# The order of VectorE's work in one step of a software-pipelined edge pass (graph attention, first and second layer)

**Trace summary.** One profiled execution on the slowest core, in us unless ns is written; L12 is line 12 of the kernel. 1 busy time (PEld: TensorE's weight loads), 2 busy tenths in 40 slices (PEclk: granted clock), 3 DMA queues, 4 the chain that ended last, 5 costly groups with the idle time before them and its releaser, 6 DMA issues. The chain is left out here.

```text
span 6910.7 us, 140586 instructions
## 1 busy us (share of the span) xinstructions
PE 5196.6 (75%) x33770; PEld 4582.4 (66%) x33770; DVE 4695.2 (68%) x15453; ACT 3019.9 (44%) x10216; POOL 4721.7 (68%) x4913
## 2 busy tenths in 40 slices
PE   4888888888886389888888888656677677766652
PEld 3666666776665378787777788556666666666652
DVE  4777877777776456666666666546777777777766
ACT  2444444444443222222222222286666666666642
POOL 4777777777772277777777777307777777777764
PEclk6899999989996566667666666679999999999986
DMA  8544444444443222222222222312222222222220
GB/s 165 151 117 115 116 116 116 116 117 116 116 116 83 79 63 64 63 62 63 64 63 62 65 63 63 84 44 54 54 54 54 54 54 54 54 54 54 54 39 19
DMA packets 334901, 537.80 MB, mean 78 GB/s; under 512 B 105550, under 2 KB 222815, under 8 KB 333393
## 3 DMA queue, kind: packets, MB, share of 16 engines
q0 software_dynamic: 182080, 441.08, 25.4%
q1 hardware_dynamic: 142758, 83.65, 4.6%
q10 hardware_dynamic: 9323, 4.08, 0.3%
HBM read 491.47 MB, written 42.61 MB: 77 GB/s over the span
## 5 line engine op out<-in xcount | busy, mean ns | idle before, releaser
L973 POOL DMA_INDIRECT arena<-rows,slot_src x3232 | 3081.6, 953 | 1027.7 <-issue 959.0
L758 POOL DMA_INDIRECT arena<-msg_rows,slot_src x1624 | 1532.6, 944 | 494.7 <-issue 488.5
L2058 PE MATMUL psum<-arena 128*128 x3248 | 711.5, 303 | 580.5 <-DVE arena L2078 386.2
L1161 ACT ACTIVATE arena<-psum 128x512 f32<-128x512 bf16 x808 | 482.0, 596 | 1493.8 <-PE psum L1015 1477.3
L2058 PEld LDWEIGHTS psum<-arena 128*128 128x128 f32 x3248 | 529.5, 205 | 648.8 <-issue 648.6
L1302 DVE TENSOR_TENSOR arena<-arena,psum 128x290 f32 x1616 | 731.3, 453 | 323.8 <-DVE arena L1302 313.8
L1055 PE MATMUL psum<-arena 128*128 128x145 f32 x3232 | 951.0, 384 | 0.0
L1070 PE MATMUL psum<-arena 128*128 x3232 | 679.1, 340 | 269.9 <-DVE arena L1282 218.7
L1057 PE MATMUL psum<-arena 128*128 128x145 f32 x3232 | 875.5, 361 | 0.0
L1434 DVE TENSOR_TENSOR arena<-arena,psum 128x129 f32 x1616 | 468.9, 290 | 537.0 <-PE psum L2119 470.2
L1070 PEld LDWEIGHTS psum<-arena 128*128 128x128 f32 x3232 | 511.2, 208 | 401.0 <-issue 371.5
(11 more groups left out here) (347 smaller groups left out, 9357.5 us busy)
## 6 DMA issues: line engine op xcount, KB each, us to landing
arena<-rows,slot_src POOLq DMA_INDIRECT x3232
arena<-msg_rows,slot_src POOLq DMA_INDIRECT x1624
arena<-slot_keys SPq DMA_DIRECT2D x100, 128.0 KB
edge_alpha<-arena SPq DMA_DIRECT2D x50, 128.0 KB
arena<-edge_alpha SPq DMA_DIRECT2D x50, 128.0 KB
slot_keys<-lane_keys SPq DMA_DIRECT2D x24, 256.0 KB
arena<-rows SPq DMA_DIRECT2D x6, 1024.0 KB, 9.8
rows<-arena SPq DMA_DIRECT2D x4, 822.0 KB
```

The costliest lines, as they stand in the source:

```text
L758: pool.indirect_dma_start(out=self.buffer[:, v % U, j, :], out_offset=None, in_=self.source, in_offset=bass.IndirectOffsetOnAxis(ap=K.SRC[ ...
L973: pool.indirect_dma_start(out=E.rowbuf[:, r, j, :], out_offset=None, in_=E.source, in_offset=bass.IndirectOffsetOnAxis(ap=K.SRC[:, at:at + ...
L1161: act.activation(E.onehotT[:, v % 2, :, :], E.psT, ACT.Copy).then_inc(E.turned, 1)
L2058: pe.matmul(psH[b][:, j, :], onehotT[:, b, j, :], K.by_dst[:, bass.ds(blocks(v, j), 1), :].rearrange("p b w -> p (b w)"), start=True, stop ...
```

**Starting point.**

| | us |
|---|---|
| median of 3 runs (lowest, highest) | 6914.16 (6909.6, 6919.58) |
| the profiled execution: its own time, its span | 6912.61, 6910.7 |
| busy: PE, PEld, DVE, ACT, POOL | 5196.6, 4582.4, 4695.2, 3019.9, 4721.7 |
| last gather (L973) of the second pass starts at | 4393.9 |

**Computes.**

```python
xs = (x @ lin_w.T).reshape(N, H, C)
alpha = leaky_relu(a_src[src] + a_dst[dst] + a_edge)
m = segment_max(alpha, dst)
alpha = exp(alpha - m[dst])
alpha = alpha / (segment_sum(alpha, dst)[dst] + 1e-16)
out = segment_sum(xs[src] * alpha[..., None], dst)
```

**Change tried.** VectorE's step keeps the same operations, on the same visits, with the same waits. The addition of the first pair (with the rescaling that goes ahead of it once in 8 visits) moves from behind the one-hots to ahead of the weighting; the addition of the second pair comes between the weighting and the one-hots. Taking the visit stays first and the softmax part last. No other engine's program changes.

```diff
         if 0 <= t < VISITS:
             edge_take(E, t)
 
+        u = t - 17
+        if 0 <= u < VISITS:
+            if u % SPAN == 0:
+                words = words_loaded(K, ET.DVE, K.pair_words, u // 2, SPAN // 2)
+            block = block_in(words[u % SPAN // 2], u % 2 * 2)
+            if u and u % SPAN == 0:
+                edge_rescale(E, u, block)
+            edge_add(E, u, 0, block)
+
         u = t - 15
         if 0 <= u < VISITS:
             z, q = u // SPAN, u % SPAN
...
+        u = t - 17
+        if 0 <= u < VISITS:
+            edge_add(E, u, 1, block_in(words[u % SPAN // 2], u % 2 * 2 + 1))
+
         v = t + 3
         if 0 <= v < VISITS:
             at_least(dve, E.cast, v - ONEHOTS + 1)
...
-        u = t - 17
-        if 0 <= u < VISITS:
-            if u % SPAN == 0:
-                words = words_loaded(K, ET.DVE, K.pair_words, u // 2, SPAN // 2)
-            for k in range(2):
-                block = block_in(words[u % SPAN // 2], u % 2 * 2 + k)
-                if u and u % SPAN == 0 and k == 0:
-                    edge_rescale(E, u, block)
-                edge_add(E, u, k, block)
 
         z, p = divmod(t - SPAN, SPAN)
         if 0 <= z < NW:
             edge_dve_softmax(E, z, p)
```

**Estimate beforehand.** GpSimd was taken to bound the edge passes while they gather, so only the steps behind the last gathers gain: 6914 - 18 = 6896 us, 8 in 10 between 6884 and 6912.

**After the run.** About level: a run takes 0.43% less time than it did.

The kernel takes 6883.01 us (median of 8 runs, 6880.87 to 6888.87) against 6913.8 us (8 runs, 6909.6 to 6919.58): a ratio of 0.9957, 95% interval 0.9946 to 0.9967, so 0.43% faster, some 30 us.

What follows compares the result with a forecast made beforehand.

Steps and rivals of the forecast that it cites:

- GpSimd bounds the gathering, and VectorE's order cannot shorten it: Edge passes while gathering: 3232 GpSimd gathers take 3081.6 us, hardly ever waiting for a free row buffer; VectorE's order cannot shorten that.
- The loop behind the gathers: 17 steps behind each pass's last gather: one pair of scatters and a 453 ns addition leave the loop.
- The forecast of 18 us: Steps behind both passes' last gathers: a little under half of 41.1 us of VectorE's waits goes, 9 us a pass.
- how much of VectorE's waits would go: Behind the last gathers: of 41.1 us, a little under half, as TensorE's work and softmax parts in 8 of 17 steps remain.
- The way to a slower kernel: First pass: later one-hots delay TensorE's fourth selection and the take; 0.1 us in each of 404 steps gives 6936 us; slower 0.07.
- the order leaves the gathering as it is: Edge passes: the change acts only where no gather is left, the 17 steps behind each pass's last gather, about 60 us each.

**Why the prediction was right in kind and too small in size.**

The main cause: the new order shortens the 17 steps that are left in each edge pass when the last row has been gathered, from 62.15 and 59.38 us to 43.29 and 47.03 us, 31.2 us in all. With the new order in these steps alone the kernel had a ratio of 0.9963 to the kernel before; with the new order only in the steps before them, 1.0002. Most of the gain is the order itself, as one pair of TensorE's scatters no longer lies between one weighting and the next; the rest, some 5 to 12 us, comes from TensorE's higher clock in these steps.

- **GpSimd bounds the gathering, and VectorE's order cannot shorten it: right, but for a few us that are told below.** VectorE's idle time ahead of additions and weighting fell by 366 us over the run, and the kernel gained 30 us; the rest became waits for rows and for TensorE's selection. Read by idle time alone, the change would have looked twelve times as large as it was.

- **The loop behind the gathers: right as to the scatters, wrong as to the addition.** The step before was weighting, first addition, two scatter pairs one after the other, next weighting; the prediction took one pair and one addition of 453 ns out of it. One step at the full granted clock, kernel before (start, length, engine, line; the bracket holds the idle time before and its releaser; L1239 is the weighting, L1302 an addition, L1054 opens a scatter pair):

```profile
4441.80 0.69 DVE L1239 TENSOR_TENSOR arena<-arena,psum 128x512 f32<-128x512 f32 x1 [0.98 <-PE psum L1057]
4442.41 0.45 DVE L1302 TENSOR_TENSOR arena<-arena,psum 128x290 f32 x1
4443.01 0.22 PE L1054 MATMUL psum<-arena 128*128 128x145 bf16 x1 [0.82 <-DVE arena L1302]
...
4443.23 0.46 DVE L1302 TENSOR_TENSOR arena<-arena,psum 128x290 f32 x1 [0.37 <-DVE arena L1302]
...
4443.75 0.24 PE L1054 MATMUL psum<-arena 128*128 128x145 bf16 x1
...
4444.67 0.69 DVE L1239 TENSOR_TENSOR arena<-arena,psum 128x512 f32<-128x512 f32 x1 [0.92 <-PE psum L1057]
```

  From weighting to weighting 2.87 us; TensorE's first pair starts only at 4443.01, behind weighting and first addition, its second at 4443.75, and VectorE idles 0.92 us before the next weighting. One step of the changed kernel, also at the full clock (L1248 is the weighting, L1305 an addition):

```profile
2188.54 0.46 DVE L1305 TENSOR_TENSOR arena<-arena,psum 128x290 f32 x1
2188.92 0.68 DVE L1248 TENSOR_TENSOR arena<-arena,psum 128x512 f32<-128x512 f32 x1
2189.14 0.22 PE L1054 MATMUL psum<-arena 128*128 128x145 bf16 x1 [0.43 <-DVE arena L1305]
...
2189.51 0.45 DVE L1305 TENSOR_TENSOR arena<-arena,psum 128x290 f32 x1
2190.02 0.24 PE L1054 MATMUL psum<-arena 128*128 128x145 bf16 x1
...
2190.34 0.46 DVE L1305 TENSOR_TENSOR arena<-arena,psum 128x290 f32 x1 [0.37 <-PE psum L1057]
...
2191.06 0.69 DVE L1248 TENSOR_TENSOR arena<-arena,psum 128x512 f32<-128x512 f32 x1 [0.27 <-PE psum L1057]
```

  From weighting to weighting 2.14 us: the first pair (2189.14) starts while VectorE weights, and the second (2190.02) right behind the second addition. So the step lost 0.73 us, and that is the pair (0.74 us from the first pair's start to the second's before). The addition did not leave the loop: the next weighting waits for the second pair, that pair for the second addition, and this addition stands behind the weighting, where the first one stood. Weighting, one addition, one pair, weighting is what is left: 0.59, 0.51 and 1.04 us from start to start, against 0.61, 0.60, 0.74 and 0.92 before. The forecast of 18 us was not added up from this loop, so the slip did not enter the sum.

- **The term that was mis-sized: how much of VectorE's waits would go.** The prediction counted 41.1 us of them in the two stretches, 29.2 us of the weighting for the scatter and 11.9 us of one addition for the other, and let a little under half go, 18 us, as TensorE's own work and the softmax parts would still bound a step. In fact the first fell to 3.0 us and the second to 2.4, 35.7 us less, while the additions' own waits for the scatter, which the 41.1 us leave out, rose from 6.4 to 12.2 us. The stretches shrank by 31.2 us. With TensorE's clock held high by extra matmuls in both orders, the order alone gave 18.0 us (109.80 to 91.85 us), and that is the least it gives by these traces, as the extra matmuls delay the new order a little. That the forecast has the same figure is chance: it was set as a share of waits at the clock of the kernel before.

  What the prediction left out is that TensorE's work has no fixed length here. Before, TensorE stood idle for the additions, and its granted clock was at 0.5 (1.2 GHz) for much of the stretches, 0.68 and 0.70 in the mean. A step there, to set beside the one of 2.87 us, took 3.86 us, and two matmuls of a pair took 0.78 us instead of 0.46:

```profile
2186.25 0.69 DVE L1239 TENSOR_TENSOR arena<-arena,psum 128x512 f32<-128x512 f32 x1 [1.97 <-PE psum L1057]
...
2187.53 0.78 PE L1055 MATMUL psum<-arena 128*128 128x145 f32 x2
...
2190.11 0.69 DVE L1239 TENSOR_TENSOR arena<-arena,psum 128x512 f32<-128x512 f32 x1 [1.91 <-PE psum L1057]
```

  With the new order TensorE idles for 17 us of the two stretches instead of 32, and their granted clock was 0.96 and 0.79. With the old order and eight extra matmuls of zeros a step, TensorE's granted clock was 0.97 and 0.94, and the kernel took 6896.0 us where the kernel before takes 6906.86 on the same chip. The same stretches took 109.80 us, against 121.53 and 115.23 us in two traces of the old order without the extra matmuls. So some 5 to 12 of the 31 us come by way of the clock. The Trainium skill, "TensorE: Matmul & The Clock Gate", section "Part 1: The HAM clock gate (the "warmup" mystery)", says that the array's clock depends on how busy it has been of late. The traces agree: in the first pass's stretch the old order had 0.68 and 0.81 without the extra matmuls and 0.97 with them.

- **The way to a slower kernel: seen, and harmless, as the prediction thought.** The prediction named one: in the first pass the one-hots, now behind both additions, could delay TensorE's fourth selection of destination rows, with it the next take, and so GpSimd. They did delay the selection: ahead of the next take VectorE waited 200.5 us for it over the first pass, where the kernel before waited 28.4. GpSimd's waits for a free row buffer did not grow: 28.3 us for ScalarE's copy and 1.8 us for VectorE's take, against 34.7 and 2.7 before.

- **That the order leaves the gathering as it is: not quite.** The first pass's gathers took 2050.8 us instead of 2042.4 and the second's 2027.8 instead of 2033.2. This repeats: with the new order during the gathers the first pass's took 2045.7 to 2050.8 us in three traces and the second's 2026.8 to 2029.7; with the old order 2037.1 to 2042.4 and 2033.2 to 2036.5. The two nearly cancel. What goes with it in the traces is told in the last section; no run isolated the cause.

**What to carry to other kernels.**

In a software pipeline bound by one engine, reorder the other engines' work for the stretches in which that engine has stopped: count the steps that are left then and read the waits there; here those were the only waits whose removal the kernel's time showed. Put a step's release of a buffer ahead of work that does not need it, so that the next engine's first half runs under this engine's work; here that took one scatter pair, 0.73 us, out of a step. And when a change takes idle time from TensorE, allow for a higher granted clock: here a pair of matmuls took 0.78 us at half the clock and 0.46 us at the full one.

**What the runs showed of the hardware.**

- The kernel gained time from more work on TensorE. In the old order, eight matmuls of 128x145 zeros a step, 0.67 us in all, were put into its idle time in the steps behind the gathers. The granted clock of these stretches was then 0.97 and 0.94, against 0.68 and 0.70 in one trace without them and 0.81 and 0.70 in another, and the kernel ran some 11 us faster (ratio 0.9987, 0.9977 to 0.9996).

- GpSimd's gathers are longer beside some of VectorE's instructions. A gather takes 0.945 us as a rule; in the first pass 82 of 1616 before and 147 after took over 1.00 us. Nearly all of the long ones ran beside a softmax instruction that reads and writes only SBUF. Before, that holds for 81 of the 82: of the 342 gathers that ran beside such an instruction 81 were long, of the other 1274 one. After, 147 of 371 were long, and none of the other 1245. Two such places, before and then after (L1331 to L1336 are softmax instructions):

```profile
696.27 0.69 DVE L1331 TENSOR_TENSOR_SCAN arena<-arena 128x256 f32<-128x256 bf16 x1
696.36 1.35 POOL L973 DMA_INDIRECT arena<-rows,slot_src  x1 [0.30 <-issue]
697.00 0.75 DVE L1333 TENSOR_TENSOR_SCAN arena<-arena 128x255 f32<-128x255 bf16 x1
```

```profile
657.42 0.69 DVE L1334 TENSOR_TENSOR_SCAN arena<-arena 128x256 f32<-128x256 bf16 x1
657.55 1.32 POOL L973 DMA_INDIRECT arena<-rows,slot_src  x1 [0.30 <-issue]
658.15 0.75 DVE L1336 TENSOR_TENSOR_SCAN arena<-arena 128x255 f32<-128x255 bf16 x1
```

  With the new order the softmax part falls on other places of a gather's time, with 147 long gathers instead of 82 in the first pass and 72 instead of 87 in the second. The Trainium skill, "SBUF — State Buffer", section "Who interferes with whom", says that a VectorE instruction with two SBUF inputs contends with a GpSimd instruction that reads SBUF. These rows fit it in the main: in the first pass of the changed kernel 139 of the 147 long gathers ran beside a softmax instruction with two SBUF inputs, and 8 beside ones with a single SBUF input alone; 209 gathers beside one with two inputs stayed short. That they are cause and effect was only read from the traces, not tried.
